# A fused transformer block: the cross-attention queries kept as one high and one low block, and their product with the keys' weights in 64-row tiles, two heads at a time

## The edit

- `qs` becomes `qs_hi` and `qs_lo`; each holds its part of the four heads of a quarter on all 128 partitions (two heads on each half). ScalarE and VectorE fill each with one instruction in place of two.
- `wk_hi` and `wk_lo` hold each weight once (8 blocks of 256 columns in place of 16); the load of a quarter is one transfer in place of two.
- "qp" becomes a pair event: the odd head's event makes both heads of the pair, in 12 matmuls of 64 rows, the even and the odd head in turn on rows 0 to 63 and 64 to 127, each head into a bank of its own. Both banks are copied out after the pair's last matmul.
- All seven lists of events are put in a new order. Shown of them is how the list of a middle group begins, and where its pairs stand. In the new list the banked events in TensorE's order are: S1, PV-1, S2, qp pair (1: 2, 3), out3, q2, S3, S4, qp pair (2: 0, 1), S5, y0, S6, y1, qp pair (2: 2, 3), PV0, PV1, S7, F3, S8, S9, F3, S10, F3, PV2, q3, PV3, PV4, Aq, Ak, qp pair (3: 0, 1), qp pair (3: 2, 3), F3, out0, S11, PV5, PV6, S12, S13, AS, AS, F4, F4, PV7, PV8, PV9, S14, S15, AS, AS, F4, F4, q4, Av, out1, PV10, PV11, qp pair (4: 0, 1), APV0, PV12, qp pair (4: 2, 3), PV13, q5, F6, S16, APV1, PV14, qp pair (5: 0, 1), out2. Of these, out, AS, Av and APV use tiles of 64 columns before and after.
- `pe.sem_inc(pe_passed, 1)` is an increment that nothing waits for.

```diff
 ORDER = [
-    ("PV", -1), ("CX", 3), ("F1",), ("LN", "F"), ("qp", 1, 1), ("qp", 1, 2), ("S", 1), ("qp", 1, 3), ("PH", 0),
...
+    ("S", 1), ("PV", -1), ("X0",), ("qp", 1, 2), ("CX", 3), ("S", 2), ("F1",), ("LN", "F"), ("PH", 0), ("PL", 0),
+    ("qp", 1, 3), ("EX", 1), ("out", 3), ("q", 2), ("RC", 1), ("EX", 2), ("DT", 0), ("S", 3), ("RC", 2), ("F1a",),
...
@@ -233,6 +234,14 @@
     BANKS[_i] = {e: n % NBANK for n, e in enumerate(e for e in LISTS[_i] if e[0] in BANKED)}
 
 
+PAIR_EVENTS = {"qp": 2}
+
+
+def banks_filled(e):
+
+    return (0, 2)[e[-1] % 2] if e[0] in PAIR_EVENTS else 1
+
+
 def freed_by_act(e):
 
     return e[0] in ("S", "F4")
@@ -240,15 +249,15 @@
 
 
 def n_full(e):
-    return int(e[0] in BANKED)
+    return int(e[0] in BANKED and banks_filled(e) > 0)
 
 
 def n_pair(e):
-    return int(e[0] in PAIRED)
+    return banks_filled(e) if e[0] in PAIRED else 0
 
 
 def n_moved_d(e):
-    return int(e[0] in BANKED and not freed_by_act(e))
+    return banks_filled(e) if e[0] in BANKED and not freed_by_act(e) else 0
 
 
 def n_moved_a(e):
@@ -327,6 +336,8 @@
 
 def release_event(e):
 
+    if e[0] in PAIR_EVENTS:
+        return e[:-1] + (e[-1] | 1,)
     return {"S": ("EX",) + e[1:], "F4": ("F4b",) + e[1:2]}.get(e[0], e)
 
 
@@ -362,7 +373,7 @@
 
 
         wq_hi, wq_lo = sb("wq_hi", [P, KD, INNER], F16), sb("wq_lo", [P, KD, INNER], F16)
-        wk_hi, wk_lo = sb("wk_hi", [P, HX, D], F16), sb("wk_lo", [P, HX, D], F16)
+        wk_hi, wk_lo = sb("wk_hi", [P, HX // 2, D], F16), sb("wk_lo", [P, HX // 2, D], F16)
         wv_hi, wv_lo = sb("wv_hi", [P, KD, INNER], F16), sb("wv_lo", [P, KD, INNER], F16)
         wo_hi, wo_lo = sb("wo_hi", [P, 8, D], F16), sb("wo_lo", [P, 8, D], F16)
         w3_hi, w3_lo = sb("w3_hi", [P, 3, KD, D], F16), sb("w3_lo", [P, 3, KD, D], F16)
@@ -386,7 +397,7 @@
         xh = an = xn = on = rows
         halves = sb("halves", [P, 2, 2, D], F16)
         turned = {c: sb(f"turned{c}", [P, 2, 2, KD, P], F16) for c in "XAF"}
-        qs = sb("qs", [P, 2, QH, GT], F16)
+        qs_hi, qs_lo = sb("qs_hi", [P, 2, 2, GT], F16), sb("qs_lo", [P, 2, 2, GT], F16)
         qp_hi, qp_lo = sb("qp_hi", [P, 2, KD, GB, QH, S], F16), sb("qp_lo", [P, 2, KD, GB, QH, S], F16)
         E = sb("E", [P, NE, 2, 2, P], F32)
         nmax, den, rden = sb("nmax", [P, NE, 2], F32), sb("den", [P, NE, 2], F32), sb("rden", [P, NE, 2], F32)
@@ -426,7 +437,7 @@
 
         stg = sT[:].rearrange("p a b -> p (a b)")
         wq_st = stg.rearrange("p (k e) -> p k e", k=KD)
-        wk_st = [o[:, r].rearrange("p a b -> p (a b)").bitcast(F32) for o in (o_hi, o_lo) for r in range(2)]
+        wk_st = [o[:, r].rearrange("p a b -> p (a b)").bitcast(F32)[:, 0:2 * D] for o in (o_hi, o_lo) for r in range(2)]
 
         ps = [st.enter_context(nc.psum_tensor(f"bank{i}", [P, 512], F32)) for i in range(NBANK)]
 
@@ -460,7 +471,7 @@
         conv_mid, tap, tanh_done, s_done = sem("conv_mid"), sem("conv_tap"), sem("tanh_done"), sem("s_done")
         g_steps, sc_done, c2_done, nf_done, n_done = sem("g_steps"), sem("sc_done"), sem("c2_done"), sem("nf_done"), sem("n_done")
         nT_in = [sem("nT_in0"), sem("nT_in1")]
-        out_in, dve_passed = sem("out_in"), sem("dve_passed")
+        out_in, dve_passed, pe_passed = sem("out_in"), sem("dve_passed"), sem("pe_passed")
 
         block = st.enter_context(nc.Block())
         rows2 = lambda t: t.rearrange("(t p) d -> p t d", p=P)
@@ -507,9 +518,8 @@
 
                 c = w * QH * EX
                 sp.dma_start(wq_st[:, :, c:c + 256], wq[:, c:c + 256].rearrange("(k p) e -> p k e", p=P)).then_inc(wq_in[w], 16)
-                for half in range(2):
-                    sp.dma_start(wk_st[w][64 * half:64 * half + 64, :],
-                                 wkT[c:c + 256, :].rearrange("(h e) d -> e h d", e=EX)).then_inc(wk_in[w], 16)
+                sp.dma_start(wk_st[w].rearrange("p (h d) -> p h d", d=D),
+                             wkT[c:c + 256, :].rearrange("(h p) d -> p h d", p=P)).then_inc(wk_in[w], 16)
 
             def load_ctx(n, buf):
                 sp.dma_start(cst[:, buf, 0], ctx_n[n].rearrange("(k p) d -> p k d", p=P)).then_inc(c_in[buf], 16)
@@ -720,7 +730,7 @@
                     k = e[0]
                     if k in BANKED:
                         bank = ps[it.bank(e)]
-                    if k in PAIRED:
+                    if k in PAIRED and banks_filled(e):
                         act.wait_ge(full, it.thru(n_full, e))
                     if k == "WQ":
                         w = e[1]
@@ -728,8 +738,8 @@
                         act.activation(wq_hi[:, :, 256 * w:256 * w + 256], wq_st[:, :, 256 * w:256 * w + 256], ACT.Copy).then_inc(wq_high, 1)
                     elif k == "WK":
                         w = e[1]
-                        act.wait_ge(wk_in[w], 32)
-                        act.activation(wk_hi[:, QH * w:QH * w + QH, :].rearrange("p a b -> p (a b)"), wk_st[w], ACT.Copy).then_inc(wk_high, 1)
+                        act.wait_ge(wk_in[w], 16)
+                        act.activation(wk_hi[:, 2 * w:2 * w + 2, :].rearrange("p a b -> p (a b)"), wk_st[w], ACT.Copy).then_inc(wk_high, 1)
                     elif k == "C0":
                         split_high(e[1], 32 * (e[1] // 2 + 1))
                     elif k == "nH":
@@ -740,13 +750,13 @@
                         act.activation(halves[:, 0], rows[:], ACT.Copy).then_inc(rows_hi[c], 1)
                     elif k == "q":
                         par = e[1] % 2
-                        for pr in range(2):
-                            r = slice(64 * pr, 64 * pr + 64)
-                            last = act.activation(qs[r, par, pr::2, :], two(bank[r, :]), ACT.Copy, scale=EX ** -0.5)
-                        last.then_inc(hi_ready, 1)
+                        act.activation(qs_hi[:, par], two(bank[:]), ACT.Copy, scale=EX ** -0.5).then_inc(hi_ready, 1)
                     elif k == "qp":
-                        act.activation(qp_hi[:, e[1] % 2, :, :, e[2], :], bank[:].rearrange("p (k b q) -> p k b q", k=KD, b=GB),
-                                       ACT.Copy).then_inc(hi_ready, 1)
+                        w, h = e[1:]
+                        if h % 2:
+                            for g in (h - 1, h):
+                                act.activation(qp_hi[:, w % 2, :, :, g, :], ps[it.bank(("qp", w, g))][:].rearrange("p (k b q) -> p k b q", k=KD, b=GB),
+                                               ACT.Copy).then_inc(hi_ready, 1)
                     elif k == "PH":
                         act.wait_ge(scaled, 16 * i + (e[1] + 1))
                         if it.key > 0 or e[1] >= NP:
@@ -878,7 +888,7 @@
                         dve.wait_ge(wq_high, e[1] + 1)
                         dve.tensor_tensor(wq_lo[:, :, c], wq_st[:, :, c], wq_hi[:, :, c], ALU.subtract).then_inc(wq_split, 1)
                     elif k == "WK":
-                        h = slice(QH * e[1], QH * e[1] + QH)
+                        h = slice(2 * e[1], 2 * e[1] + 2)
                         dve.wait_ge(wk_high, e[1] + 1)
                         dve.tensor_tensor(wk_lo[:, h, :].rearrange("p a b -> p (a b)"), wk_st[e[1]],
                                           wk_hi[:, h, :].rearrange("p a b -> p (a b)"), ALU.subtract).then_inc(wk_split, 1)
@@ -898,14 +908,15 @@
                     elif k == "q":
                         par = e[1] % 2
                         dve.wait_ge(hi_ready, it.thru(n_pair, e))
-                        for pr in range(2):
-                            r, o = slice(64 * pr, 64 * pr + 64), slice(64 - 64 * pr, 128 - 64 * pr)
-                            last = dve.scalar_tensor_tensor(qs[o, par, pr::2, :], two(bank[r, :]), EX ** -0.5, qs[r, par, pr::2, :],
-                                                            ALU.mult, ALU.subtract)
-                        last.then_inc(moved_d, 1)
+                        dve.scalar_tensor_tensor(qs_lo[:, par], two(bank[:]), EX ** -0.5, qs_hi[:, par], ALU.mult, ALU.subtract).then_inc(moved_d, 1)
                     elif k == "qp":
-                        d = (slice(None), e[1] % 2, slice(None), slice(None), e[2], slice(None))
-                        low(qp_lo[d], bank[:].rearrange("p (k b q) -> p k b q", k=KD, b=GB), qp_hi[d]).then_inc(moved_d, 1)
+                        w, h = e[1:]
+                        if h % 2:
+                            for g in (h - 1, h):
+                                d = (slice(None), w % 2, slice(None), slice(None), g, slice(None))
+                                dve.wait_ge(hi_ready, it.thru(n_pair, e) - (h - g))
+                                dve.tensor_tensor(qp_lo[d], ps[it.bank(("qp", w, g))][:].rearrange("p (k b q) -> p k b q", k=KD, b=GB), qp_hi[d],
+                                                  ALU.subtract).then_inc(moved_d, 1)
                     elif k == "out":
                         low(oT_lo[:, 2 * e[1]:2 * e[1] + 2, :], two(bank[:]), oT_hi[:, 2 * e[1]:2 * e[1] + 2, :]).then_inc(moved_d, 1)
```

(15 more changed lines are left out.)

## The program it belongs to

```python
# x: (64, 64, 256), ctx: (64, 256, 256), float32; 16 heads of 64
x = x + xattn(layernorm(x), ctx, Wq, Wkv, Wo, bo)
x = x + attn(layernorm(x), ...)      # self-attention, 16 heads of 16, scores times a distance
x = x + ffn(layernorm(x), ...)       # quantised weights, a depthwise convolution, silu

def xattn(x1, x2, Wq, Wkv, Wo, bo):
    q = split_heads(x1 @ Wq)
    k, v = map(split_heads, split(x2 @ Wkv))
    attn = softmax(einsum('bhid,bhjd->bhij', q, k) * 64 ** -0.5)
    out = einsum('bhij,bhjd->bhid', attn, v)
    return merge_heads(out) @ Wo + bo
```

## Where the time went without the edit

| what | value |
|---|---|
| time, median of 3 runs | 1439.38 us (1438.94 to 1440.15) |
| the profiled execution: its time | 1440.32 us |
| the profiled execution: its span | 1438.5 us |
| TensorE matmuls busy | 1328.5 us, 92% of the span |
| TensorE weight loads busy (they overlap matmuls) | 1142.4 us, 79% |
| VectorE busy | 1192.1 us, 83% |
| ScalarE busy | 1153.4 us, 80% |
| GpSimd busy | 1051.9 us, 73% |
| the chain of work that ended last: share of TensorE | 79% |
| of it, the line of most three-part products (L1083) | 54% |
| of it, the line of the product that is changed (L1120) | 7% |
| mean granted TensorE clock | 0.971 |

### Profiler output for the unedited kernel

How to read it: one execution, slowest core, us unless ns; L and a number is a source line. 1 busy time by engine, 2 the same in 40 slices (tenths; PEclk the granted TensorE clock), 3 DMA queues, 4 the chain that set the end, 5 groups by cost and what they waited for, 6 DMA issues and landing times.

```text
span 1438.5 us, 43300 instructions
## 1 busy us (share of the span) xinstructions
PE 1328.5 (92%) x14340; PEld 1142.4 (79%) x14340; DVE 1192.1 (83%) x2479; ACT 1153.4 (80%) x2620; POOL 1051.9 (73%) x1274
## 2 busy tenths in 40 slices
PE   2989999999999999999999999999999999998613
PEld 1878788888888888888888888888888888887412
DVE  5767989898888989898888989888998989886634
ACT  4887788888888988888889888888889888876322
POOL 2767887878697887869688787969698787867130
PEclk9999999999999999999999999999999999999865
DMA  7574836555574646556474546556464645556121
GB/s 187 121 171 92 167 79 128 119 109 130 103 152 91 130 104 135 117 110 131 97 148 105 117 111 129 121 110 141 93 134 116 124 109 119 116 90 111 23 51 30
DMA packets 480961, 164.47 MB, mean 114 GB/s; under 512 B 427024, under 2 KB 478352, under 8 KB 480912
## 3 DMA queue, kind: packets, MB, share of 16 engines
q1 hardware_dynamic: 480912, 163.83, 54.7%
HBM read 50.51 MB, written 4.19 MB: 38 GB/s over the span
## 4 chain that ended last, share of the span: by engine, by line
PE 79%; DMA 5%; DVE 5%; ACT 4%; POOL 4%; issue 2%; SPq 2%; POOLq 0%; DVEq 0%; ACTq 0%
PE bank L1083 54%; PE bank L1120 7%; PE bank L1158 5%; PE bank L1220 3%; PE bank L1197 3%; DMA pT<-prob 2%; PE bank L1227 2%; PE bank L1233 2%; PE bank L1208 1%; PE bank L1186 1%; DMA o_lo<-in_wkT 1%; DVE cv L987 1%; ACT E L786 1%; POOL prob L667 1%; SPq L571 1%
## 5 line engine op out<-in xcount | busy, mean ns | idle before, releaser
L667 POOL TENSOR_TENSOR prob<-E,prob 128x512 f16<-128x512 f32 x256 | 310.4, 1218 | 76.2 <-ACT prob L755 75.0
L1083 PE MATMUL bank<-pT,c_hi 128*128 128x256 f16 x2048 | 349.6, 274 | 4.8 <-DMA pT<-prob 3.9
L653 POOL TENSOR_SCALAR E<-E,rden 128x256 f32<-128x256 f32 x512 | 254.8, 514 | 120.8 <-DVE rden L893 120.5
L1083 PE MATMUL bank<-c_hi,qp_hi 128*128 128x256 f16 x1024 | 280.0, 273 | 3.9 <-DVE qp_lo L872 1.8
L1083 PE MATMUL bank<-pT,c_lo 128*128 128x256 f16 x1024 | 280.0, 273 | 0.0
L1083 PE MATMUL bank<-c_lo,qp_hi 128*128 128x256 f16 x1024 | 279.7, 273 | 0.0
L1083 PE MATMUL bank<-c_hi,qp_lo 128*128 128x256 f16 x1024 | 279.7, 273 | 0.0
L786 ACT ACTIVATE E<-bank,nmax 128x256 f32<-128x256 f32 x512 | 236.2, 474 | 18.0 <-DVE nmax L888 15.7
L1083 PEld LDWEIGHTS bank<-pT,c_hi 128*128 128x128 f16 x2048 | 195.7, 98 | 36.3 <-issue 11.2
L872 DVE TENSOR_TENSOR o_lo<-bank,o_hi 128x512 f16<-128x512 f32 x256 | 172.1, 684 | 44.6 <-ACT o_hi L758 43.7
L755 ACT ACTIVATE prob<-E 128x512 f16<-128x512 f32 x256 | 160.9, 634 | 38.0 <-POOL E L653 21.6
(11 more groups left out here) (148 smaller groups left out, 3368.1 us busy)
## 6 DMA issues: line engine op xcount, KB each, us to landing
cst<-in_ctx_n SPq DMA_DIRECT2D x64, 256.0 KB, 3.1
cst<-in_ctx_t SPq DMA_DIRECT2D x64, 256.0 KB, 3.4
xin<-in_x SPq DMA_DIRECT2D x16, 256.0 KB, 2.8
x<-in_x SPq DMA_DIRECT2D x16, 256.0 KB, 2.7
pT<-prob SPq DMA_TRANSPOSE x256, 3.1
kd<-k SPq DMA_DIRECT2D x128, 32.0 KB, 2.0
out_dram<-yo SPq DMA_DIRECT2D x16, 256.0 KB, 4.8
sT<-in_wq SPq DMA_DIRECT2D x4, 256.0 KB, 7.4
```

The lines of the kernel that those rows point to most:

```text
L653: last = pool.tensor_scalar(E[:, slot, :, j, :], E[:, slot, :, j, :], rden[:, slot, j:j + 1], 1.0, ALU.mult, ALU.mult)
L667: pool.tensor_tensor(flat(prob[:, e[1] % NP, 1]), flat(E[:, e[1] % NE]), flat(prob[:, e[1] % NP, 0]), ALU.subtract).then_inc(p_low, 1)
L1083: last = pe.matmul(o, a, b, start=(k == 0), stop=(k == n - 1))
```

## On the chip

The kernel now needs 1.1% more time.

The changed kernel takes 1455.03 us (median of 4 runs, 1452.36 to 1458.75), the kernel before 1439.16 us (1436.1 to 1440.15). The ratio is 1.0112, 95% interval 1.0091 to 1.0132: 1.1% slower. The profiled execution took 1452.36 us, its span is 1450.5 us.

A forecast was written before the change was run, and what follows sets the result against it. TensorE was taken to set the time. Products save 28 us, tiling changes take back some 17, leaving 11, and the start gains 3: 1439 - 11 - 3 = 1425 us, range 1408 to 1437 us.

The forecast's parts named there:

- What TensorE gets back shortens every group: In the groups: TensorE's matmuls fill 80.00 of 80.00 us, so its savings shorten each group if other engines keep up.
- Row tiles run two at a time, 28 us less of products: In the pairs' query products: 64-row products overlap in twos, taking 84 us where the full-row ones took 112.
- Eleven more changes of tiling per group at 0.10 us: In a middle group's new order: switching tile shape for the pairs costs 1.1 us per group, some 17 us.
- Two banks that fill together may cost a little, and the new orders may win it back: At the pairs: two banks fill and wait together for their copies; a small cost, given no number, perhaps regained.
- The start gains 2 to 3 us: At the start: four weight loads and half the bytes go, so the first rows' transpose issues 2 to 3 us earlier.
- The strongest way to the slow side, tiles that don't overlap (1492 us): In the pairs' products: 12 follow one another where 8 did, adding 56 us, less 3 at the start; slower overall 0.09.
- Fewer copies relieve ScalarE and VectorE, which are not the limit: At the query copies: fewer relieve ScalarE (69.50 of 80.00 us busy) and VectorE (70.61); no time gain counted.

## Afterwards

### Why the prediction was wrong

The forecast was 1425 us, 1.0% faster; measured were 1455.03 us, 1.1% slower. The main cause of the slowdown is instruction fetch. The change brings 64 more TensorE instructions into a loop body of 1917 (13 passes, one for each middle group), and moves its start; at its new place the body, by the count of instructions, touches nine blocks of 256 instructions, and eight are kept (an estimate that fits all six kernels run), so it is fetched again in every pass: 98 fetches of 16 KB between 300 and 1200 us, where the kernel before had none. At each of the twelve jumps back TensorE pauses, 12.3 us in all, and goes on 1.72 to 1.87 us after the end of a fetch. With the loop moved by 100 idle instructions and nothing else changed, the fetches stopped and the changed kernel went from 1455.03 to 1442.27 us, 12.8 us of the 15.9 us it had lost. The kernel before, moved by 180, got 97 such fetches and 33 us more. Size and place act together: neither length is too long by itself, since 1981 instructions stayed in when moved by 100 and 1917 did not when moved by 180.

That is less than half of the miss. Of the 30 us between 1425 and 1455 the fetches are 12.8; 17 us are left with the fetches gone (1442.27 us). Most of these lie in the groups, whose gain was used up by new pauses: 0.29 us more per group instead of 0.65 less, an estimate of 15 us in 16 groups. The forecast gain of 3 us at the start did not last either.

Point by point:

- **"What TensorE gets back shortens every group."** Right that TensorE set the pace (80.00 us of 80.00, a group every 81.51 us). The step that failed is what stands behind it, that the only other claims on TensorE's time are changes of tiling and other engines' copies. Its own instruction supply was left out; it costs 0.88 us per group (82.68 against 81.80 with the loop moved), and the twelve pauses at the jumps back are 12.3 us, about the 12.8 us that went with the fetches.
- **Row tiles run two at a time, 28 us less of products.** Right. Two 64-row products start every 0.11 us, so a group's 96 take 5.23 us (48 x 0.109) where its 64 full ones took 6.98: 1.75 us less, 28 us in 16 groups.
- **Eleven more changes of tiling per group at 0.10 us.** Right: 27 changes and 2.68 us per group after, 16 and 1.54 us before; 1.1 us of the 1.75 go there.
- **"Two banks that fill together may cost a little, and the new orders may win it back."** This is the second step that failed, a cost put at nothing: the orders don't win it back. With the fetches gone a group still has 0.74 us of pauses where the kernel before had none: 0.41 us and 0.13 us before two of the eight pairs of heads, and 0.20 us between the value product and the output product behind it. So a group takes 81.80 us, 0.29 more than before, not 0.65 less; some 0.2 us of the difference are in none of these rows. For the 0.41 the trace gives no releaser; in the same place of the kernel with 128-row products under the new orders it gives ScalarE's copies out of the transposes of the feed-forward part (1.10 us), whose two banks that pair fills, so the bank is the likely cause there, which was not shown by a run.
- **The start gains 2 to 3 us.** Too small, and it didn't last. The first transpose is issued at 13.23 us in place of 17.01 and the first product starts at 17.15 in place of 24.77, 7.6 us earlier; but at the second value product only 0.6 us are left (242.7 against 243.3). The groups in between take longer by the rest; why was not tried.
- **The strongest way to the slow side, tiles that don't overlap (1492 us),** did not happen. Instruction fetch, the right one, was no rival on the list.
- **"Fewer copies relieve ScalarE and VectorE, which are not the limit."** Dismissed on busy time alone. By that they aren't the limit, but with full-row products and the copies in halves put back under the new orders the kernel takes 1482.98 us, 40.7 us more than with tiles (1442.27), and only 0.6 us of the 2.74 us per group is TensorE's own work; the rest are pauses, most of them before pairs that, by the trace, wait for banks. So the single copies are likely part of what makes the pair events bearable, which is argued and not shown: no run changed the copies alone.

### What to carry to other kernels

Where one engine is full for a whole loop, count its instructions before and after a change, and look at the DMA queue of instructions: a body that touches one block more than is kept is fetched anew in each pass, and the place of the loop counts as much as its length. A run with idle instructions ahead of the loop tests it without touching the body. Distrust the releaser that a trace names for a pause at a loop's head; here it was a copy that merely ended near it. And a cost that "may be won back" by a new order belongs into the sum with a number: here it ate the whole gain of the cheaper product.

### What the runs showed of the hardware that was not expected

- A loop body of 1917 or 1981 TensorE instructions, 7.5 and 7.7 blocks of 16 KB, can stay in the engine: no instruction packet between 300 and 1200 us. At other places, where by the count of instructions it touches nine blocks, either needs nine packets per pass (97 or 98 in the same stretch), and each of the twelve jumps back waits until 1.69 to 1.89 us after the end of a fetch.
- The pauses at the jumps are alike in the two kernels that fetch (12.3 and 13.4 us in all), but what a group loses differs: 0.88 us in one kernel, 2.29 in the other, with waits elsewhere behind the pauses.
- 100 idle instructions ahead of everything, in the kernel before, where TensorE waits 24.8 us anyway, left the groups of the loop untouched from its second pass on (81.51 us per group) but came with 7.8 us more (1446.49 against 1438.71 us), in the code around the loop and in its first pass. The cause is open.
- Two 64-row products with banks of their own start in the 0.11 us of one 128-row product, and going into or out of 64 rows costs 0.10 us like a change to 64 columns.
